# A bottleneck FFN's last two layers kept in one on-chip token buffer, with the biases and gains moved to other engines

## The edit

Each group has a token buffer `x[j % NX]` of its own (10 of them in `last`, 6 in `first`). Residual, normalisation, gamma and beta are all done in place in it, and layer 3 reads it there: `mid`, `x_bias`, `y` and `normed` are gone. The up bias is one more matmul in each of the four up products of a step (`pick` has ones in rows 0 and 32, `up_rows` holds the high and the low parts of all biases in these rows); PE reads the row number into a register for it. Gelu is written back to PSUM, and high and low parts are taken from there; the down product then waits for the low part instead of for gelu. A transposed group is copied by two instructions on two PSUM banks each instead of four. Gamma and beta are both done on POOL, in halves of 128x1024, except in the very last step, where DVE does both. The loops are unrolled.

```diff
-    NJ = NG * len(layers)
+    NL = len(layers)
+    NJ = NG * NL
+    NX = NG if NL > 1 else 6
+    NB = ROLES * NL
+    HALF = GT // 2
...
-        src_row = pair("src_row", [P, 1], I32)
-        dst_row = pair("dst_row", [P, 1], I32)
-        row_ready = sem("row_ready")
-        out_row_ready = sem("out_row_ready")
-        x_tok = pair("x_tok", [P, GT, D])
-        x_bias = pair("x_bias", [P, GT, D])
+        IN_SPARE = 5 if NL > 1 else 0
+        x = [sb(f"x{i}", [P, GT, D], at=spare + 4 * GT * D * i if i < IN_SPARE else None) for i in range(NX)]
...
-        bias_down = pair("bias_down", [P, KB])
-        bias_up = pair("bias_up", [P, D])
-        gain = pair("gain", [P, 2, D])
-        g = pair("g", [P, 512])
...
-        y = pair("y", [P, GT, D])
-        normed = pair("normed", [P, GT, D])
+        gain = pair("gain", [P, 2, D])
+        up_rows = sb("up_rows", [P, NB * D], F32R)
+        raw_rows = sb("raw_rows", [P, NB * D])
+        pick = sb("pick", [P, P], F32R)
...
+            def load_weights(j):
+                if j >= 2:
+                    sp.wait_ge(wdhi_done, 2 * (j - 2) + 2)
+                    sp.wait_ge(wdlo_done, j - 1)
+                    sp.wait_ge(wulo_done, j - 1)
+                sp.dma_start(w_raw[j % 2][:], w_packed[bass.ds(row_of(j), 1)].rearrange("a p n -> (a p) n"))\
+                  .then_inc(w_in[j % 2], 16)
...
+            load_weights(0)
+            sp.wait_ge(rows_zeroed, 1)
+            for p in (0, 32):
+                sp.dma_start(raw_rows[p:p + 1, :].rearrange("p (r n) -> p r n", r=NB),
+                             rows_packed[layers[0] * ROLES:layers[0] * ROLES + NB, 0:1, :].rearrange("r a n -> a r n"))\
+                  .then_inc(rows_in, 16)
+            load_weights(1)
+            ahead = (1, 2, 3, NJ - 2, NJ - 1)
+            for j in range(NJ):
+                if j + 2 < NJ:
+                    load_weights(j + 2)
+                load_gain(j)
...
-            def transposes(j, h, u):
-                pe.wait_ge(x_in[u], 16 * (h + 1))
+            def transposes(j):
+                if j < NG:
+                    pe.wait_ge(x_in[j % 2], 16 * (j // 2 + 1))
+                else:
+                    pe.wait_ge(add_done, 2 * (j - NG) + 2)
+                if j:
+                    pe.wait_ge(xlo_done, 2 * j)
                 for t in range(GT):
-                    if not is_int(j, 0):
-                        pe.wait_ge(xlo_done, GT * j - GT + t + 1)
                     for k in range(KD):
-                        last = pe.transpose(bank_T[t][:, k * P:(k + 1) * P],
-                                            x_tok[u][:, t, k * P:(k + 1) * P], ident[:])
-                    last.then_inc(tr_done, 1)
...
+            def down(j):
+                u = j % 2
+                pe.wait_ge(xlo_done, 2 * j + 2)
                 pe.wait_ge(wdlo_done, j + 1)
                 for m in range(KB):
+                    if j:
+                        pe.wait_ge(hlo_done, KB * (j - 1) + m + 1)
                     ms = slice(m * P, (m + 1) * P)
                     product(pe, bank_D[m][:], [((wd_hi[u][:, k, ms], wd_lo[u][:, k, ms]),
                                                 (xT_hi[:, k, :], xT_lo[:, k, :])) for k in range(KD)])\
                         .then_inc(down_done, 1)
...
+            def up(j):
+                u = j % 2
+                at = layers[j // NG] * NG + j % NG
+                row = pe.value_load(tab_row[0:1, at:at + 1], min_val=layers[0] * ROLES, max_val=layers[0] * ROLES + NB - 1)
+                own = up_rows[:, bass.ds(row * D - layers[0] * ROLES * D, D)]
                 pe.wait_ge(hlo_done, KB * j + KB)
                 pe.wait_ge(wulo_done, j + 1)
+                if j == 0:
+                    pe.wait_ge(rows_lo, 1)
+                    pe.wait_ge(pick_made, 2)
                 for t in range(GT):
-                    if not (is_int(j, 0) and t < 2):
+                    if j or t >= 2:
                         pe.wait_ge(y_done, GT * j + t - 1)
                     ts = slice(t * P, (t + 1) * P)
-                    product(pe, bank_U[t % 2][:], [((h_hi[u][:, k, ts], h_lo[u][:, k, ts]),
-                                                    (wu_hi[u][:, k, :], wu_lo[u][:, k, :])) for k in range(KB)])\
-                        .then_inc(up_done, 1)
+                    pe.matmul(bank_U[t % 2][:], pick[:], own, start=True, stop=False)
+                    for k in range(KB):
+                        pe.matmul(bank_U[t % 2][:], h_hi[u][:, k, ts], wu_hi[u][:, k, :], start=False, stop=False)
+                        pe.matmul(bank_U[t % 2][:], h_hi[u][:, k, ts], wu_lo[u][:, k, :], start=False, stop=False)
+                        last = pe.matmul(bank_U[t % 2][:], h_lo[u][:, k, ts], wu_hi[u][:, k, :],
+                                         start=False, stop=(k == KB - 1))
+                    last.then_inc(up_done, 1)
...
+            transposes(0)
+            for j in range(NJ):
+                down(j)
+                if j + 1 < NJ:
+                    transposes(j + 1)
...
+                if j:
+                    up(j - 1)
...
+            def gelu(j):
                 act.wait_ge(wdhi_done, 2 * j + 2)
                 for m in range(KB):
                     act.wait_ge(down_done, KB * j + m + 1)
-                    if not is_int(j, 0):
-                        act.wait_ge(hlo_done, KB * j - KB + m + 1)
-                    act.activation(g[m][:], bank_D[m][:], ACT.Gelu, bias=bias_down[u][:, m:m + 1]).then_inc(gelu_done, 1)
+                    act.activation(bank_D[m][:], bank_D[m][:], ACT.Gelu, bias=bias_down[j % 2][:, m:m + 1]).then_inc(gelu_done, 1)
                     act.wait_ge(gelu_done, KB * j + m + 1)
-                    act.activation(h_hi[u][:, m, :], g[m][:], ACT.Copy).then_inc(hhi_done, 1)
-            def norm(j, h, u):
+                    act.activation(h_hi[j % 2][:, m, :], bank_D[m][:], ACT.Copy).then_inc(hhi_done, 1)
...
-            def shift_gain(j, h, u, t):
-                v.wait_ge(mul_done, GT * j + t + 1)
-                v.tensor_tensor(normed[u][:, t, :], normed[u][:, t, :], gain[u][:, 1, :], ALU.add).then_inc(add_done, 1)
...
+            def residual(j, t):
                 v.wait_ge(up_done, GT * j + t + 1)
-                v.tensor_tensor(y[u][:, t, :], bank_U[t % 2][:], x_bias[u][:, t, :], ALU.add).then_inc(y_done, 1)
...
+            split_down(0)
+            v.wait_ge(rows_hi, 1)
+            v.tensor_tensor(up_rows[32:33, :], raw_rows[32:33, :], up_rows[32:33, :].bitcast(F32), ALU.subtract)\
+             .then_inc(rows_lo, 1)
+            for i in range(2):
+                transposed_lo(0, i)
+            for j in range(NJ):
+                split_up(j)
+                hidden_lo(j, 0)
+                if j + 1 < NJ:
+                    split_down(j + 1)
+                hidden_lo(j, 1)
+                if j + 1 < NJ:
+                    transposed_lo(j + 1, 0)
+                if j:
+                    residual(j - 1, 0)
+                if j + 1 < NJ:
+                    transposed_lo(j + 1, 1)
+                if j:
+                    residual(j - 1, 1)
+                    statistics(j - 1, 0)
+                    residual(j - 1, 2)
+                    statistics(j - 1, 1)
+                    residual(j - 1, 3)
+                    statistics(j - 1, 2)
+                    statistics(j - 1, 3)
+                    aggregate(j - 1)
...
+                residual(j, t)
+                statistics(j, t)
+            aggregate(j)
+            v.wait_ge(gain_in[j % 2], 16 * (j // 2 + 1))
             for t in range(GT):
+                v.wait_ge(norm_done, GT * j + t + 1)
+                v.tensor_tensor(x[j % NX][:, t, :], x[j % NX][:, t, :], gain[j % 2][:, 0, :], ALU.mult).then_inc(last_mul, 1)
+                if t:
+                    v.wait_ge(last_mul, t)
+                    v.tensor_tensor(x[j % NX][:, t - 1, :], x[j % NX][:, t - 1, :], gain[j % 2][:, 1, :], ALU.add).then_inc(last_add, 1)
+            v.wait_ge(last_mul, GT)
+            v.tensor_tensor(x[j % NX][:, GT - 1, :], x[j % NX][:, GT - 1, :], gain[j % 2][:, 1, :], ALU.add).then_inc(last_add, 1)
         @block.gpsimd
...
-            def add_bias(j, h, u):
-                pool.wait_ge(x_in[u], 16 * (h + 1))
-                pool.wait_ge(bup_in[u], 16 * (h + 1))
-                if not is_int(j, 0, 1):
-                    pool.wait_ge(y_done, GT * j - GT)
-                pool.tensor_tensor(x_bias[u][:], x_tok[u][:],
-                                   bias_up[u][:].rearrange("p (a n) -> p a n", a=1).broadcast_to([P, GT, D]),
-                                   ALU.add).then_inc(xb_done, 1)
...
+            def gain_shift(j):
+                u = j % 2
+                pool.wait_ge(gain_in[u], 16 * (j // 2 + 1))
+                for i in range(2):
+                    ts = slice(i * HALF, (i + 1) * HALF)
+                    pool.wait_ge(norm_done, GT * j + (i + 1) * HALF)
```

(236 more changed lines are left out.)

127 lines of the change are left out of this document (58 added, 69 removed).

## What the kernel has to compute

```python
h = einsum('bsh,bhk->bsk', x, W_down[role]) + b_down[role][:, None, :]     # 512 -> 256
h = gelu(h)
u = einsum('bsk,bkh->bsh', h, W_up[role]) + b_up[role][:, None, :]         # 256 -> 512
y = x + u
yn = (y - mean(y)) * rsqrt(var(y) + 1e-5)
out = yn * gamma[role][:, None, :] + beta[role][:, None, :]
```

## Where the time went without the edit

| | |
|---|---|
| time, median of 3 | 2810.54 us (2810.19 to 2811.39) |
| profiled execution, span | 2805.3 us |
| busy, whole span | PE 2535.6 us, DVE 1224.9, ACT 950.6, POOL 446.5 |
| `last`, about 2350 us to the end | the page's slices 34 to 40 |

### One profiled run, no edit

One profiled execution on the slowest core, in us unless ns is written; L12 is line 12 of the kernel. 1 busy time (PEld: TensorE's weight loads), 2 busy tenths in 40 slices (PEclk: granted clock), 3 DMA queues, 4 the chain that ended last, 5 costly groups with the idle time before them and its releaser, 6 DMA issues. The chain is left out here.

```text
span 2805.3 us, 30112 instructions
## 1 busy us (share of the span) xinstructions
PE 2535.6 (90%) x11256; PEld 2061.6 (73%) x11256; DVE 1224.9 (44%) x1669; ACT 950.6 (34%) x1291; POOL 446.5 (16%) x364
## 2 busy tenths in 40 slices
PE   5777999999989999999999999989999996877764
PEld 4654788888878888887788888878888885656553
DVE  4885333323243342223333422243342223888786
ACT  3543333222233332223433222234332222544442
POOL 2664000000000000000000000000000002566666
PEclk9988999999999999999999999999999998988997
DMA  4545111011121112111011121021111114455552
GB/s 165 199 168 186 39 45 45 30 75 45 60 76 45 45 45 75 45 45 76 31 50 54 42 78 45 30 75 45 45 45 45 45 45 151 162 197 190 181 190 98
DMA packets 46348, 235.31 MB, mean 84 GB/s; under 512 B 5200, under 2 KB 5200, under 8 KB 23120
## 3 DMA queue, kind: packets, MB, share of 16 engines
q1 hardware_dynamic: 37648, 171.54, 17.6%
q0 software_dynamic: 8640, 62.92, 5.5%
HBM read 192.50 MB, written 41.94 MB: 84 GB/s over the span
## 5 line engine op out<-in xcount | busy, mean ns | idle before, releaser
L1120 DVE TENSOR_TENSOR h_lo<-g,h_hi 128x512 fp32r<-128x512 f32 x256 | 177.3, 693 | 785.8 <-ACT h_hi L1028 785.8
L57 PE MATMUL bank<-h_hi,w_hiB 128*128 128x512 f32 x1152 | 449.2, 390 | 11.7 <-DVE h_lo L1097 11.7
L58 PE MATMUL bank<-h_lo,w_hiB 128*128 128x512 f32 x1152 | 448.6, 389 | 0.0
L59 PE MATMUL bank<-h_hi,w_loB 128*128 128x512 f32 x1152 | 448.2, 389 | 0.0
L1025 ACT ACTIVATE g<-bank,bias_cols 128x512 f32<-128x512 f32 x256 | 176.5, 689 | 658.0 <-PE bank L59 410.6
L59 PE MATMUL bank<-o_hi,w_loA 128*128 128x512 f32 x768 | 304.1, 396 | 0.0
L58 PE MATMUL bank<-o_lo,w_hiA 128*128 128x512 f32 x768 | 304.0, 396 | 0.0
L57 PE MATMUL bank<-o_hi,w_hiA 128*128 128x512 f32 x768 | 303.7, 395 | 0.0
L1173 POOL COPY x_tok<-target_bias 128x1024 f32 x16 | 16.0, 1037 | 1611.6 <-PE bank L870 1611.6
L967 ACT ACTIVATE w_hiB<-w_raw 128x2048 fp32r<-128x2048 f32 x37 | 71.0, 1920 | 566.3 <-PE bank L59 566.3
L57 PEld LDWEIGHTS bank<-h_hi,w_hiB 128*128 128x128 f32 x1152 | 216.2, 188 | 58.3 <-issue 6.7
(11 more groups left out here) (192 smaller groups left out, 4543.9 us busy)
## 6 DMA issues: line engine op xcount, KB each, us to landing
w_raw<-in_units_a SPq DMA_DIRECT2D x32, 1024.0 KB, 4.8
w_raw<-in_units_b SPq DMA_DIRECT2D x32, 1024.0 KB, 4.8
w_raw<-in_w_packed SPq DMA_DIRECT2D x30, 1025.0 KB, 5.0
w_raw<-in_units_c SPq DMA_DIRECT2D x16, 1024.0 KB, 4.8
last_gain<-in_rows_packed SPq DMA_DIRECT2D x20, 512.0 KB, 4.4
mid<-last_normed POOLq DMA_DIRECT2D x10, 1024.0 KB, 6.7
last_x_tok<-mid POOLq DMA_DIRECT2D x10, 1024.0 KB, 8.6
x_tok<-x SPq DMA_DIRECT2D x16, 512.0 KB, 7.0
```

The source lines that it names most:

```text
L57: pe.matmul(out, lh, rh, start=(i == 0), stop=False)
L58: pe.matmul(out, lh, rl, start=False, stop=False)
L59: last = pe.matmul(out, ll, rh, start=False, stop=(i == len(terms) - 1))
L1120: v.tensor_tensor(h_lo[:, j, cols(n)], g[q % 2][:], h_hi[:, j, cols(n)].bitcast(F32), ALU.subtract).then_inc(hlo_done, 1)
```

## Timing with the edit

New time over old: 0.963, so faster.

The changed kernel takes 2704.2 us (median of 4, 2701.6 to 2706.5) against 2810.4 us: the ratio is 0.963, with a 95% interval of 0.962 to 0.964. The prediction was 2724 us, faster, with 2685 to 2768 as the range.

A forecast was written before the change was run, and what follows sets the result against it. The exchange between DVE and GpSimd was taken to bound the FFN stages. Saving 4.2 us a step over some 26 of 30 steps gives 109 us, against 20 to 25 us of costs: 2724 us, range 2685 to 2768.

The forecast's parts named there:

- the up bias addition: FFN steps: GpSimd's 4.6 us addition, behind which it asks for a group's tokens, leaves the chain.
- a serial chain of GpSimd and DVE: In `ffn_layers`, the exchange between DVE and GpSimd sets the pace, not TensorE; one step is 20.9 us.
- TensorE's wait for tokens: FFN steps: TensorE waits 44.5 us in ten steps, as GpSimd requests tokens only behind its 4.6 us bias addition.
- The round trip through DRAM: FFN steps: the trip through `mid` leaves the GpSimd and DVE chain; no size of its own given.
- Beta moved to GpSimd: FFN steps: DVE's four beta additions leave the chain; GpSimd gets beta, about 9.2 us a step.
- the way to a slower kernel: DVE's two weight splits stall 3.5 us each behind GpSimd, plus TensorE's register read: 22 us steps, about 2840 us; slower 0.06.
- The size of a step: FFN stages: a step should take about 16.7 us, 4.2 us less than before.
- the forecast's two sums: Work per FFN step: GpSimd 15 us with small operations and DMA issues, TensorE 15.2 us for 16 transposes and 52 matmuls.
- near-equal limit: FFN steps: TensorE, with four matmuls more, and GpSimd come close to equal limits in a step of about 16.7 us.
- the transposes: TensorE's work per FFN step: 16 transposes counted with 52 matmuls at 0.223 us, together 15.2 us.
- 4.2 us less for each: FFN stages: some 26 of 30 steps run at the steady pace and save 4.2 us each, giving 109 us.
- What stands against it: Two GpSimd clears before each stage's first gather, longer serial end, TensorE's register read before each up product: 20 to 25 us.

## Looking back

### Why the prediction was right, and in which steps it was not

**The main cause.** The gain of 106 us (2810.4 to 2704.2 us) comes from taking the up bias addition off GpSimd, which costs 4.6 us in each step. With that addition put back in place of the bias matmul and all else as changed, the kernel took 2807.3 us, the kernel before's time (ratio 0.9992, 0.9982 to 1.0001). With three quarters of the addition left out of the kernel before, and no other part of the change in it, it took 2727.1 us, 81 us less. By that run's 81 us for 3.4 us of addition, the whole 4.6 us would be worth about 110 us, an estimate; the change measured 106. The other parts come to nothing as a sum, not one by one: beta on GpSimd costs 17.5 us (below), so if the parts add up, the rest gives about as much back. Which of them does is not shown.

**What bounds the kernel in these stages: right.** The prediction read a serial chain of GpSimd and DVE out of the profile, though GpSimd was busy for only 16% of the span and 65 of 100 us in the stage. GpSimd's timeline of the kernel before adds up to the step of 20.9 us, with its wait for DVE's beta in it, and the step follows the addition: 17.6 us with a quarter of it in the kernel before, 16.5 us in the changed kernel without it, 21.0 us in the changed kernel with it put back.

**TensorE's wait for tokens: a symptom.** Before, TensorE waited 44.5 us in 200 us for tokens, and the prediction counted this among what GpSimd's lateness costs. That held in the last stage: in the changed kernel the wait is 0.0 in its steady part. In the first stage some of it stayed (12.6 us between 60 and 200 us). The round trip through DRAM, named beside it as something taken off the chain, is worth nothing where beta is on GpSimd: with it put back into the changed kernel, issued early by GpSimd, the kernel took 2705.2 us against 2704.2. Issued late, by SyncE behind its wait for an earlier group's beta, the same trip cost nearly the whole gain (2800.4 us): when it is issued counts, and not the traffic. What it costs beside beta on DVE, as in the kernel before, no run shows.

**Beta moved to GpSimd, booked as part of the gain: wrong.** With beta alone put back on DVE, the changed kernel took 2686.7 us, so this part costs 17.5 us. The wait of 4.9 us that it removed from GpSimd came back as 5.75 us of own work, and GpSimd's chain makes a step of 16.5 us. With beta on DVE a step is 15.1 us, and DVE, busy 99 of 100 us, sets it. And GpSimd now runs about 10.5 us in one piece, beside which DVE's two weight splits stand still: the median of one rose from 1.22 to 3.42 us. TensorE waits for DVE in the middle of its up product, as its timeline in the changed kernel shows; with beta on DVE this wait is 1.1 us:

```profile
2470.66 0.50 PE L384 MATMUL last_up<-last_up_rows,last_pick 128*128 x1 [2.48 <-DVE last_x L514]
```

The splits that stand still are the mechanism which the prediction had named as the way to a slower kernel, at 3.5 us each and with 2840 us as its price. It is there, at 3.42 and 2.73 us; but it does not set the step, since GpSimd's chain still does and DVE keeps up with it (95 of 100 us busy, standing still included), and TensorE's wait of 2.5 us fits into the step. So the whole move of beta costs 17.5 us, and not the 136 us by which 2840 lies above the measured time. That the 17.5 us come from GpSimd's longer chain and not from the splits is read from these timelines; no run separates the two. The Trainium skill, page "SBUF — State Buffer", section "Who interferes with whom", says that a DVE instruction with two SBUF inputs contends with a GpSimd instruction that reads SBUF. The trace agrees, as the splits from SBUF take 3.42 and 2.73 us beside GpSimd's beta, and the hidden tile's split with a PSUM input takes 0.68 us.

**The size of a step: near in the last stage, in part by luck.** 16.7 us was forecast, and 16.5 us is measured where a group is gathered or scattered. But the forecast's two sums were 15 us for GpSimd and 15.2 for TensorE, and nothing in them fills the step up to 16.7. GpSimd's own work in such a step is 14.0 us; its waits for ScalarE's normalisation (1.70 us) and for its copy of a row number (0.79 us), for which the sum had no term, make it 16.5. TensorE was to be a near-equal limit. It has 2.5 us of idle time in a step of 16.5 us, so its own work is 14.0 us and not 15.2. The term that was mis-sized is the transposes: they were priced at a large matmul's 0.223 us each, 3.6 us for sixteen, and in the changed kernel sixteen take 1.91 us. Nor is one step like the other, as the forecast had it with 4.2 us less for each. In the first stage, where GpSimd issues both a gather and a store, a step fell from about 21.5 to 18.5 us (110.35 to 128.81 us), so that stage gave 22.4 us, where eight steps at 4.2 us would be 34. In the last stage, the five steps in which GpSimd issues neither gather nor scatter fell from 20.8 to 14.7 us on the mean, and the stage gave 80.7 us. That the total came near is in part these misses balancing.

**What stands against it: somewhat oversized.** GpSimd's two clears at the start of each stage, the longer serial end and TensorE's register reads were put at 20 to 25 us together. The first gather of the last stage is issued 8.8 us after the middle layer's end instead of 4.1, that of the first stage 1.9 us later than before, and from the start of the last matmul to the end it is 34.1 us instead of 24.0: 16.7 us. The register read ahead of an up product shows no time of its own in the steady steps: the bias matmul starts at 2464.75 us, at once behind the transposes, which start at 2463.08 us and take some 1.9 us.

### What to carry to other kernels

Where no engine is full, add up the timeline of the engine that the others wait for, over one step, waits included: if the pieces make up the whole step, what leaves that chain shortens the step nearly one for one, as 3.4 us of GpSimd's addition did with 3.3. Work that an engine with time to spare can take (here 4 matmuls of some 0.3 us a step for a 4.6 us addition) is the change to make; a move from one busy engine to another, or a saved trip through DRAM that was issued early enough, has to show in that chain before it counts. When several things are changed at once, take each back by itself: here one part carried the gain and another cost a sixth of it.

### What the runs showed of the hardware that was not expected

- DVE and GpSimd hold each other up, and small operations too. Beside GpSimd's run, DVE's addition of an epsilon to 128x4 numbers took 1.43 us instead of 0.17, and beside DVE's splits GpSimd's copy of one column took 1.20 us instead of 0.20.
- The mean granted clock went with the gaps. Before, in the stretch from 2450 to 2550 us, it was 0.86, with TensorE idle 4.4 us ahead of each group's transposes, which then took 421 ns each in the median. In the same stretch of the changed kernel, with the gaps down to 2.5 us, it was 0.98 and the median 272 ns. So TensorE's own work in a step is shorter by the clock as well; since TensorE waits in both kernels, that is not what set the step.
